# Two of the eight low halves of the up weights computed on GpSimd instead of VectorE

## What was changed

In POOL's program, ahead of the tiles, there are now two subtractions, the low halves `wul` of experts 0 and 1, each behind the wait for its high half. DVE's loop over `wul` starts at expert 2. Both engines count into the same semaphore, `wl_ready`, and PE still waits for eight.

```diff
@@ experts, POOL
+            for e in range(2):
+                pl.wait_ge(s["wh_ready"], e + 1)
+                nc.gpsimd.tensor_tensor(wul[:, e], w["u"][:, e], wuh[:, e].bitcast(F32), ALU.subtract).then_inc(s["wl_ready"], 1)
             passes(pl, step)
             add(TILES, ROUND - 1)
             pl.wait_ge(s["added"], 16 * TILES)
@@ experts, DVE
-            for e in range(E):
+            for e in range(2, E):
                 dve.wait_ge(s["wh_ready"], e + 1)
                 nc.vector.tensor_tensor(wul[:, e], w["u"][:, e], wuh[:, e].bitcast(F32), ALU.subtract).then_inc(s["wl_ready"], 1)
             low_x(0)
```

## The program it belongs to

```python
scores_topk, idx = jax.lax.top_k(scores, TOP_K)
weights = jax.nn.softmax(scores_topk, axis=-1)
...
up = moe_linear(xf, ids, w_up)          # row i times w_up[ids[i]], [1024, 256]
u, gate = jnp.split(up, 2, axis=-1)
h = u * jax.nn.silu(gate)
down = moe_linear(h, ids, w_down)       # row i times w_down[ids[i]], [256, 512]
...
out = jnp.sum(down * weights[..., None], axis=-2)
```

## Where the time went without the edit

| | |
|---|---|
| time, median of 3 runs (lowest, highest) | 1250.93 us (1249.7, 1254.27) |
| time of the profiled execution | 1255.61 us |
| its span | 1253.9 us |
| mean granted TensorE clock | 0.891 |
| PE busy | 1060.5 us (85%) |
| DVE busy | 805.5 us (64%) |
| ACT busy | 542.9 us (43%) |
| POOL busy | 458.5 us (37%) |

### Its profile

One profiled execution on the slowest core, in us unless ns is written; L12 is line 12 of the kernel. 1 busy time (PEld: TensorE's weight loads), 2 busy tenths in 40 slices (PEclk: granted clock), 3 DMA queues, 4 the chain that ended last, 5 costly groups with the idle time before them and its releaser, 6 DMA issues. The chain is left out here.

```text
span 1253.9 us, 23550 instructions
## 1 busy us (share of the span) xinstructions
PE 1060.5 (85%) x6568; PEld 649.7 (52%) x6569; DVE 805.5 (64%) x1962; ACT 542.9 (43%) x869; POOL 458.5 (37%) x571
## 2 busy tenths in 40 slices
PE   4998459998999899999983778720899999999995
PEld 2555124443444344443321555520788888888885
DVE  3663458886788688888801888865655555555553
ACT  1565006665666566666670121216333333333331
POOL 1344402221222122222231287770245555555553
PEclk9999559999999999999996766755899999999998
DMA  4687980444445444553005576541244444444443
GB/s 151 215 271 251 145 125 7 81 86 82 64 81 88 80 67 85 87 86 55 13 11 168 189 248 218 205 159 41 42 81 81 80 82 80 80 84 80 80 80 51
DMA packets 103730, 133.50 MB, mean 106 GB/s; under 512 B 14041, under 2 KB 77918, under 8 KB 102498
## 3 DMA queue, kind: packets, MB, share of 16 engines
q1 hardware_dynamic: 86754, 105.14, 35.3%
q0 software_dynamic: 16896, 27.34, 12.1%
HBM read 83.05 MB, written 49.12 MB: 105 GB/s over the span
## 5 line engine op out<-in xcount | busy, mean ns | idle before, releaser
L687 ACT ACTIVATE att_prob<-att_ps 128x384 f32<-128x384 f32 (+2 forms) x384 | 298.8, 812 | 218.7 <-PE att_ps L645 218.5
L745 DVE TENSOR_REDUCE att_negmax<-att_ps 128x1 f32<-128x512 f32 (+3 forms) x512 | 293.2, 587 | 114.6 <-PE att_ps L595 68.7
L595 PE MATMUL att_ps<-att_ks,att_qs 96*128 96x512 bf16 (+3 forms) x768 | 257.7, 348 | 48.9 <-DMA att_ks<-k_parts 21.8
L726 POOL TENSOR_SCALAR_AFFINE_SELECT att_prob<-att_prob 128x256 f32<-128x256 f32 x256 | 103.9, 406 | 413.5 <-ACT att_prob L687 413.2
L645 PE MATMUL att_ps<-att_qs,att_ks 98*128 98x512 bf16 (+3 forms) x768 | 244.5, 330 | 1.8 <-ACT att_prob L687 1.3
L595 PEld LDWEIGHTS att_ps<-att_ks,att_qs 96*128 96x128 bf16 x768 | 76.3, 99 | 227.4 <-issue 118.3
L621 PE MATMUL att_ps<-att_prob,att_vs 128*32 128x512 f32 (+3 forms) x1536 | 165.2, 503 | 1.8 <-POOL att_prob L726 1.8
L1364 POOL DMA_INDIRECT exp_gb<-batch_gates,exp_batch x72 | 70.6, 980 | 183.4 <-DVE exp_y L1381 97.0
L1271 PE MATMUL exp_ps<-exp_wuh,exp_xth 128*128 x288 | 121.7, 423 | 16.6 <-DVE exp_xtl L1386 16.6
L1355 POOL DMA_INDIRECT out<-exp_y,exp_token x72 | 114.5, 1590 | 28.7 <-issue 21.6
L745 DVE TENSOR_REDUCE att_negmax_far<-att_ps 128x1 f32<-128x128 f32 (+3 forms) x256 | 122.8, 480 | 0.1
(11 more groups left out here) (168 smaller groups left out, 1574.2 us busy)
## 6 DMA issues: line engine op xcount, KB each, us to landing
att_qs<-q_parts SPq DMA_DIRECT2D x96, 128.0 KB, 4.6
att_ks<-k_parts SPq DMA_DIRECT2D x96, 128.0 KB, 7.6
exp_x<-x_by_expert SPq DMA_DIRECT2D x72, 129.0 KB, 2.1
v_tiles<-prj_va SPq DMA_DIRECT2D x32, 256.0 KB, 3.5
att_vs<-v_tiles SPq DMA_DIRECT2D x16, 512.0 KB, 9.3
wu<-in_wu SPq DMA_DIRECT2D x8, 1024.0 KB, 7.4
q_parts<-prj_parts SPq DMA_DIRECT2D x16, 384.0 KB, 2.6
k_parts<-prj_parts SPq DMA_DIRECT2D x16, 384.0 KB, 2.6
```

The costliest lines, as they stand in the source:

```text
L595: ins = nc.tensor.matmul(ps[:, MX + v, 0:n], qs[g][0:PRODUCTS * DH, head, qt * P:(qt + 1) * P], ks[g][0:PRODUCTS * DH, head, k0:k0 + n], s ...
L687: nc.scalar.activation(prob[s % 2][:, head, 0:n], ps[:, ST + 2 * (c % 2):ST + 2 * (c % 2) + 2, :].rearrange("p a n -> p (a n)")[:, 0:n], A ...
L726: nc.gpsimd.affine_select(out=both, in_=both, pattern=[[0, 2], [1, P]], compare_op=ALU.is_ge, fill=0.0, base=0, channel_multiplier=-1).the ...
L745: nc.vector.tensor_reduce(out, ps[:, MX + v, 0:n], AX.X, ALU.max, negate=True).then_inc(s_used[v], 1)
```

## Timing with the edit

Run time stayed within half a per cent, up by 0.4%.

| | before | after |
|---|---|---|
| time, median of 20 runs each | 1252.53 us | 1257.44 us |
| ratio (95% interval) | | 1.004 (1.0028 to 1.0052) |
| span of the profiled execution | 1253.9 us | 1256.4 us |
| mean granted TensorE clock in it | 0.891 | 0.893 |

The change makes the kernel slower by 0.4%: 0.004 x 1252.5 is 5.0 us, with 3.5 and 6.5 us at the ends of the interval. One run of each kernel, at 1579.63 us before and 1337.41 us after, was disturbed, and the ratio leaves both out.

A forecast was written before the change was run, and what follows sets the result against it. The prediction took DVE, in one queue with POOL, to bound the opening of the experts stage: 9.0 + 6 x 2.21 = 22.3 us, ending 4.5 us later and giving 1255.4 us, between 1251.8 and 1258.6.

The forecast's parts named there:

- DVE sets the end of the opening, and a microsecond there is one at the end: Opening of the experts stage: DVE sets its end, PE idle until 887.33; behind it a chain of PE work passes delays on.
- Two passes less on DVE are worth 0.8 us at most: Up low halves: with POOL free beside it, DVE's six passes end at 876.5 instead of 877.3, gaining at most about 0.8 us.
- POOL and DVE exclude each other: Up low halves: POOL and DVE subtractions with both inputs in SBUF take turns, so the work ends at 881.8 instead of 877.3.
- The rival: Up low halves: DVE passes keep 2.21 us beside POOL; time 0.8 us less, 1250.1 us; no chance of its own given.
- The sum: Up low halves: two POOL passes, 9.0 us, plus 6 x 2.21 make 22.3 us from 859.56, moving everything behind by 4.5 us.
- The forecast time in absolute terms: Whole kernel: 1255.4 us, between 1251.8 and 1258.6; within 0.5% was given 82%, slower by over 0.5% 16%, faster 2%.
- Whether the order of the passes matters: Up low halves on POOL and DVE: taken in turns in whatever order, the work is 22.3 us.
- the holding back: Opening: if POOL's second pass is held back, its turn comes at the latest at DVE's x of tile 0; PE's start moves alike.

## Looking back

### Why the prediction was right

The forecast was 1255.4 us (1251.8 to 1258.6), 4.5 us over the time before as it was known then, 1250.93 us from three runs. It was right in its direction, size and mechanism; these are its steps. The opening below is the time from ACT's first high half to PE's transposes of h of tile 0, and a pass is a subtraction over 128x2048 float32, the low half of one expert's up weights.

**DVE sets the end of the opening, and a microsecond there is one at the end.** Right. In the kernel before, PE's transposes of h of the first tile stood behind DVE's eight up low halves, its eight down low halves and h, and came 29.71 us after ACT's first high half, with PE idle for the last 3.98 us. After the change that took 34.08 us. What followed took 366.6 us and 367.9 us, and 366.4 to 367.7 us in four more kernels whose openings were 28.91 to 33.64 us long, so nothing beyond that scatter was given back. The kernels measured 1252.53 and 1257.44 us, a ratio of 1.004 (1.0028 to 1.0052), or 3.5 to 6.5 us.

**Two passes less on DVE are worth 0.8 us at most.** Right. ACT delivers a high half every 1.81 us, so DVE can't begin on the third until 5.54 us after ACT's first, where it used to begin on the first at 1.94 us. With POOL only filling tiles with zeros in the place of its two subtractions, DVE's six passes ran at 2.2 us each and the opening was 28.91 us, 0.80 us shorter than before. The time of that kernel wasn't distinguishable from before (0.999, 0.9968 to 1.0012).

**POOL and DVE exclude each other.** Right, and this is the main cause of the outcome. In the kernel after, POOL's second pass took 6.57 us where its first took 4.53, and DVE's second 6.61 us where it takes 2.28 alone, since each waited for the other to end; two POOL and six DVE passes filled 22.03 us without overlap, against 17.70 us for eight DVE passes. With DVE's second input taken from PSUM (other values, the same number and shape of passes) and POOL's subtractions unchanged, all eight passes had their own length (2.28 and 4.55 us), and the opening fell from 34.08 to 28.96 us. The forecast had seen the mechanism in the kernel before, where two small DVE instructions that take 183 ns each as a rule needed 2.20 us together beside a POOL multiplication and ended 0.15 us behind it. That was one meeting of small instructions; that whole passes exclude each other in the same way is what these two kernels show. The rival, that DVE's passes run on at their own length beside POOL's subtractions for 0.8 us less, came about only where one of DVE's inputs lay in PSUM.

The Trainium skill, page "SBUF — State Buffer", section "Who interferes with whom", says that a DVE instruction with two SBUF inputs contends with a GpSimd instruction that reads SBUF and not with one that only writes it. The runs agree on both halves: 6.61 us beside POOL's subtraction, 2.28 us beside POOL's fills of 1.80 us.

**The sum.** The queue was forecast as 9.0 + 13.3 = 22.3 us and measured 22.03; the opening was to grow by 4.5 us and grew by 4.37. POOL's passes were estimated at 4.5 us each from a 2.33 us pass over half the columns; they took 4.53 and, less its wait, 4.38 us, together 0.1 us under the estimate. DVE's six took 13.12 us less their waits, 0.1 us under 6 x 2.21 = 13.26, since the two that had waited did their work in 2.16 and 2.15 us.

**The forecast time in absolute terms.** The measured 1257.44 us is 2.0 us over the forecast. 1.6 us of that is the starting point: the kernel before measured 1250.93 us in three runs and 1252.53 us in twenty. The rest is 0.4 us, below the scatter.

**Whether the order of the passes matters.** The forecast said that any order gives the same sum, also one in which DVE holds POOL back until it works on x. The sum held to 0.4 us, but the holding back didn't happen: no engine waited for more than one instruction of the other, and whichever waited got the next turn. With POOL given the last two experts instead of the first two, so that DVE started as early as before the change, the opening was still 33.64 us; with POOL given one expert it was 31.94 us. The loss went with the number of POOL passes and hardly with their place. So the late start of DVE in the kernel after, which is visible in its trace, isn't what costs the time.

### What to carry to other kernels

Before work is moved from VectorE to GpSimd to run beside it, look at where their operands lie. If VectorE's instructions read two inputs from SBUF and GpSimd's read SBUF too, as the float32 subtractions here did, the two form one queue, and the move is worth the VectorE pass less the GpSimd pass: 2.21 - 4.4 us here, a loss for each piece moved. The sign to look for in a profile is an instruction whose maximum is far above its median and which ends its own usual length, or less, behind the end of an instruction of the other engine (here 2.15 us behind it, after 6.61 us); its busy time hides a wait. And a producer that feeds the pieces one by one caps the gain from sharing them: here the best case was 0.8 us for the first two passes, of 2.21 us each.

### What the runs showed of the hardware

- Two engines that exclude each other, each with its next instruction ready, took turns instruction by instruction: POOL 4.53, DVE 2.16, POOL 4.38, DVE 2.15 us in the kernel after. DVE didn't run its whole row of passes first, nor did POOL.
- A DVE subtraction with one input in PSUM ran beside a POOL subtraction in its usual 0.41 us (256 columns) and 2.28 us (2048 columns). The form with both in SBUF took 5.21 us in place of 1.21, or 6.61 in place of 2.28.
- A subtraction over 128x2048 float32 took 4.53 us on POOL and 2.28 us on DVE; a fill of that size on POOL took 1.80 us and didn't stretch DVE's passes.
